# Last stage of a graph kernel: the shift on GpSimd, the stores issued by SyncE

### What does this kernel compute?

```python
ax = _spmm(vals, rows, cols, x, n)
ax = alph * _spmm(vals, rows, cols, ax, n)
f = ax - x
f = jnp.nan_to_num(f, nan=0.0, posinf=100000.0, neginf=-100000.0)
return jnp.clip(f, -10.0, 10.0)
...
x = _layernorm(x + _L1_gnn_ref(...), axis=-1)
```

### What was edited?

GpSimd makes the shift of a block after the difference of the block three later, in two operations. SyncE issues the store of a block after the loads of the block eight later. The difference has four places instead of two, and GpSimd waits for the clip of four blocks earlier.

```diff
@@ -209,7 +210,7 @@
         same_a = carve(P, 2, G, P)
         again()
         fh, fa, fo = (carve(P, RING, CH * D) for _ in range(3))
-        fv, fpos, fneg = (carve(P, 2, CH * D) for _ in range(3))
+        fv, fpos, fneg = carve(P, RING, CH * D), carve(P, 2, CH * D), carve(P, 2, CH * D)
         fstat, fmv, fscale = carve(P, 2, CH, 6), carve(P, RING, CH, 2), carve(P, RING, 3, CH)
         key = sb("key", [KB, 2])
         count = sb("count", [P, 2, G])
@@ -252,8 +253,8 @@
         n_mm, n_sq, n_hd = (sem(n) for n in ("n_mm", "n_sq", "n_hd"))
         n_xin, n_hout = sem_ring("n_xin"), sem_ring("n_hout")
         f_in, f_out = sem_ring("f_in"), sem_ring("f_out")
-        f_diff, f_sum, f_stats, f_var, f_sd, f_recip, f_scale, f_done, f_clip, f_first = (
-            sem(n) for n in ("f_diff", "f_sum", "f_stats", "f_var", "f_sd", "f_recip", "f_scale", "f_done", "f_clip", "f_first"))
+        f_diff, f_sum, f_stats, f_var, f_sd, f_recip, f_minus, f_scale, f_done, f_clip, f_first = (
+            sem(n) for n in ("f_diff", "f_sum", "f_stats", "f_var", "f_sd", "f_recip", "f_minus", "f_scale", "f_done", "f_clip", "f_first"))
         block = ctx.enter_context(nc.Block())
 
         @block.sync
@@ -404,7 +405,17 @@
                     sp.wait_ge(f_first, done(b - RING))
                     load_h(b, r)
                 sp.dma_start(fa[:, r, :].rearrange("p (c d) -> p c d", c=CH), ax2_rows[:, ds(b * CH, CH), :]).then_inc(f_in[r], 16)
-            over(sp, NB, load)
+                if not (isinstance(b, int) and b < STORED):
+                    store_out(*last_of(b, r, k, STORED)[0:2])
+
+            def store_out(b, r):
+                hold(f_done, done(b))
+                sp.dma_start(out_rows[:, ds(b * CH, CH), :], fo[:, r, :].rearrange("p (c d) -> p c d", c=CH)).then_inc(f_out[r], 16)
+            over(sp, NB, load, peel=2)
+            for b in range(NB - STORED, NB):
+                store_out(b, b % RING)
+            for r in range(RING):
+                sp.wait_ge(f_out[r], 16 * turns(r))
 
         @block.gpsimd
         def _(pool):
@@ -481,9 +492,20 @@
 
             def difference(b, r, k):
                 pool.wait_ge(f_in[r], 32 * (k + 1))
-                after(pool, f_clip, done(b - 2))
-                nc.gpsimd.tensor_tensor(fv[:, r % 2, :], fa[:, r, :], fh[:, r, :], ALU.subtract).then_inc(f_diff, 1)
+                after(pool, f_clip, done(b - RING))
+                nc.gpsimd.tensor_tensor(fv[:, r, :], fa[:, r, :], fh[:, r, :], ALU.subtract).then_inc(f_diff, 1)
+                if not (isinstance(b, int) and b < 3):
+                    shift(b - 3, (r - 3) % RING)
+
+            def shift(b, r):
+                pool.wait_ge(f_var, done(b))
+                nc.gpsimd.tensor_tensor(fscale[:, r, 2, :], zero[:, 0:CH], fmv[:, r, :, 0], ALU.subtract).then_inc(f_minus, 1)
+                pool.wait_ge(f_recip, done(b))
+                pool.wait_ge(f_minus, done(b))
+                nc.gpsimd.tensor_tensor(fscale[:, r, 2, :], fscale[:, r, 2, :], fscale[:, r, 1, :], ALU.mult).then_inc(f_scale, 1)
             over(pool, NB, difference)
+            for b in range(NB - 3, NB):
+                shift(b, b % RING)
 
         @block.scalar
         def _(act):
@@ -605,24 +627,14 @@
                                                scale=fscale[:, r, 1, c:c + 1], bias=fscale[:, r, 2, c:c + 1])
                 ins.then_inc(f_done, 1)
 
-            def store_out(b, r):
-                act.wait_ge(f_done, done(b))
-                act.dma_start(out_rows[:, ds(b * CH, CH), :], fo[:, r, :].rearrange("p (c d) -> p c d", c=CH)).then_inc(f_out[r], 16)
-
             def last(b, r, k):
                 peeled = b if isinstance(b, int) else NB
                 act.wait_ge(f_var, done(b))
                 nc.scalar.activation(fscale[:, r, 0, :], fmv[:, r, :, 1], ACT.Sqrt, bias=eps[:, 0:1]).then_inc(f_sd, 1)
                 if peeled >= 1:
                     result(b - 1, (r - 1) % RING, k if r else k - 1)
-                if peeled >= 2:
-                    store_out(b - 2, (r - 2) % RING)
-            over(act, NB, last, peel=2)
+            over(act, NB, last)
             result(NB - 1, (NB - 1) % RING, (NB - 1) // RING)
-            for b in (NB - 2, NB - 1):
-                store_out(b, b % RING)
-            for r in range(RING):
-                act.wait_ge(f_out[r], 16 * ((NB - r + RING - 1) // RING))
 
         @block.vector
         def _(dve):
@@ -894,34 +906,25 @@
                 dve.wait_ge(f_sd, done(b))
                 v.reciprocal(fscale[:, r, 1, :], fscale[:, r, 0, :]).then_inc(f_recip, 1)
 
-            def shift(b, r):
-                dve.wait_ge(f_recip, done(b))
-                v.scalar_tensor_tensor(out=fscale[:, r, 2, :], in0=fmv[:, r, :, 0], scalar=-1.0, in1=fscale[:, r, 1, :],
-                                       op0=ALU.mult, op1=ALU.mult).then_inc(f_scale, 1)
-
             def last(b, r, k):
 
                 peeled = b if isinstance(b, int) else NB
                 q = r % 2
                 dve.wait_ge(f_diff, done(b))
                 after(dve, f_sum, done(b - 2))
-                v.tensor_scalar(fpos[:, q, :], fv[:, q, :], 0.0, 10.0, ALU.max, ALU.min)
-                v.tensor_scalar(fneg[:, q, :], fv[:, q, :], 0.0, -10.0, ALU.min, ALU.max).then_inc(f_clip, 1)
+                v.tensor_scalar(fpos[:, q, :], fv[:, r, :], 0.0, 10.0, ALU.max, ALU.min)
+                v.tensor_scalar(fneg[:, q, :], fv[:, r, :], 0.0, -10.0, ALU.min, ALU.max).then_inc(f_clip, 1)
                 if peeled >= 1:
                     statistics(b - 1, (r - 1) % RING)
                 if peeled >= 2:
                     inverse(b - 2, (r - 2) % RING)
                 if peeled >= 1:
                     moments(b - 1, (r - 1) % RING)
-                if peeled >= 2:
-                    shift(b - 2, (r - 2) % RING)
             over(dve, NB, last)
             statistics(NB - 1, (NB - 1) % RING)
             inverse(NB - 2, (NB - 2) % RING)
             moments(NB - 1, (NB - 1) % RING)
-            shift(NB - 2, (NB - 2) % RING)
             inverse(NB - 1, (NB - 1) % RING)
-            shift(NB - 1, (NB - 1) % RING)
 
         @block.tensor
         def _(pe):
```

More of the change, by code:

```diff
@@ L19 @@
 RING = 4
+STORED = 8
 AHEAD = 4
@@ L202, in program @@
         hring, hsc = sb("hring", [P, RING, G * D]), sb("hsc", [P, RING, G * D])
-        carve, again = arena("late", 10000)
+        carve, again = arena("late", 10600)
         xn = carve(D + 1, RING, 2 * EB)
```

### What did one profiled run look like?

One profiled execution on the slowest core, in us unless ns is written; L12 is line 12 of the kernel. 1 busy time (PEld: TensorE's weight loads), 2 busy tenths in 40 slices (PEclk: granted clock), 3 DMA queues, 4 the chain that ended last, 5 costly groups with the idle time before them and its releaser, 6 DMA issues.

```text
span 3263.8 us, 50020 instructions
## 1 busy us (share of the span) xinstructions
PE 2283.3 (70%) x12152; PEld 1856.9 (57%) x12152; DVE 1656.8 (51%) x6519; ACT 810.5 (25%) x2165; POOL 2495.1 (76%) x2066
## 2 busy tenths in 40 slices
PE   6777766777776666565564876776777677664998
PEld 5655555555554555555553876766767677661333
DVE  6676666666666444444442433333333333323998
ACT  3454444444442000000000000000000000002999
POOL 7777777777777888888888877778877878786443
PEclk8677777687776555555555877777777777776999
DMA  7777776776775555555554545545454554544897
GB/s 211 205 217 210 205 205 203 207 216 205 204 204 170 89 90 87 88 88 88 89 90 82 132 102 105 109 107 111 97 106 99 108 109 100 107 75 116 292 296 254
DMA packets 410483, 479.41 MB, mean 147 GB/s; under 512 B 164354, under 2 KB 253058, under 8 KB 410434
## 3 DMA queue, kind: packets, MB, share of 16 engines
q1 hardware_dynamic: 216946, 311.68, 32.8%
q0 software_dynamic: 150144, 64.19, 19.5%
q10 hardware_dynamic: 43344, 103.04, 8.3%
HBM read 298.26 MB, written 180.40 MB: 147 GB/s over the span
## 4 chain that ended last, share of the span: by engine, by line
POOL 55%; issue 20%; PE 9%; DMA 8%; DVE 5%; ACT 1%; SPq 0%; DVEq 0%; ACTq 0%; POOLq 0%
POOL early L438 19%; POOL ax L445 18%; POOL axe L445 11%; POOL hd L454 7%; DMA axe<-sums,addi_a 4%; DMA ax<-sums,addi_b 3%; PE pD L1039 1%; PE pQ L962 1%; DVE late L883 1%; PE pQ L1059 1%; PE pX L1061 1%; PE pX L1062 1%; PE pQ L1061 1%; PE pX L1059 1%; PE pQ L1062 1%
## 5 line engine op out<-in xcount | busy, mean ns | idle before, releaser
L438 POOL DMA_INDIRECT early<-in_x,gidx x782 | 759.3, 971 | 238.7 <-issue 237.1
L445 POOL DMA_INDIRECT ax<-sums,addi_b x391 | 616.4, 1577 | 132.9 <-issue 115.5
L445 POOL DMA_INDIRECT axe<-sums,addi_a x391 | 610.4, 1561 | 119.7 <-issue 107.3
L1039 PE MATMUL pD<-vals,early 128*128 128x64 f32 x1960 | 331.9, 344 | 311.6 <-ACT sums L591 311.2
L591 ACT ACTIVATE sums<-pD 128x256 f32<-128x256 f32 x196 | 75.1, 383 | 1862.1 <-DMA ax<-sums,addi_b 1116.4
L1039 PEld LDWEIGHTS pD<-vals,early 128*128 128x128 f32 x1960 | 318.4, 256 | 331.6 <-issue 331.6
L1017 PE MATMUL pB<-ident,middle 128*64 128x128 f32 x3136 | 463.3, 319 | 30.3 <-DMA middle<-axe 30.3
L454 POOL DMA_INDIRECT hd<-hsc,sput x391 | 381.9, 977 | 120.0 <-issue 114.9
L1017 PEld LDWEIGHTS pB<-ident,middle 128*64 128x64 f32 x3136 | 439.9, 166 | 39.4 <-issue 30.5
L852 DVE SCALAR_TENSOR_TENSOR early<-srow,scolf,pQ 128x128 f32<-128x128 int32 (+3 forms) x392 | 197.8, 541 | 506.1 <-PE pD L1039 506.1
L1039 PE MATMUL pD<-vals,late 128*128 128x64 f32 x784 | 190.2, 424 | 276.9 <-ACT sums L591 275.1
(11 more groups left out here) (119 smaller groups left out, 3285.8 us busy)
## 6 DMA issues: line engine op xcount, KB each, us to landing
srow<-in_src_row SPq DMA_DIRECT2D x294, 256.0 KB, 4.0
middle<-axe SPq DMA_DIRECT2D x392, 128.0 KB
axe<-zero ACTq DMA_DIRECT2D x96, 512.0 KB
late<-in_xt SPq DMA_DIRECT2D x98, 256.0 KB, 5.9
hd<-late SPq DMA_DIRECT2D x98, 256.0 KB, 2.1
ax<-zero ACTq DMA_DIRECT2D x98, 256.0 KB
keep<-nf_row SPq DMA_DIRECT2D x196, 128.0 KB, 3.2
late<-hd SPq DMA_DIRECT2D x98, 256.0 KB, 3.1
```

What stands on the lines that cost most here:

```text
L438: nc.gpsimd.indirect_dma_start(rows[:, r, g % G, half_row:half_row + D], None, x, at(gidx[:, b * 2 * G + g:b * 2 * G + g + 1])).then_inc(p ...
L445: nc.gpsimd.indirect_dma_start(table_, at(addi[ph][:, col:col + 1]), sums[:, b % 2, g, :], None, compute_op=ALU.add).then_inc(into, 16)
L1039: ins = nc.tensor.matmul(half(pD, q)[:, i * D:(i + 1) * D], lhs, vals[:, q, j * D:(j + 1) * D], start=(j == i), stop=(j == js[-1]))
```

### How long did it take before?

| | |
|---|---|
| median of three runs | 3264.91 us (3264.84 to 3266.68) |
| the profiled execution's own time | 3265.53 us |
| its span | 3263.8 us |
| busy in the span | PE 2283.3 us, DVE 1656.8 us, ACT 810.5 us, POOL 2495.1 us |
| busy from 3160 to 3200 us | PE 40.00, DVE 38.91, ACT 39.21, POOL 19.04 us |
| DMA in that stretch | 0.90 busy, 296 GB/s |

### What happened to the run time?

The kernel now needs 2.0% more time.

The kernel after took 3328.42 us (3328.23 to 3333.07) beside 3264.88 us (3262.68 to 3266.68) for the kernel before on the same chip. The ratio is 1.0198, with a 95% interval from 1.0184 to 1.0212: 63.5 us more.

What follows compares the result with a forecast made beforehand. TensorE was taken to bound the last stage at 2.62 us a block. The sum was 3264.9 - 2 for lighter engines + 2 for late stores, about 3265 us; forecast 3265.5 us, between 3259 and 3280.

Steps and rivals of the forecast that it cites:

- What it adds can be hidden: Last stage: GpSimd, busy 19.1 of 40 us, has room for two operations on eight numbers a block; stores may go later.
- whether the shift would be ready in time: Last stage: reciprocal comes about 0.8 us ahead of the old shift, leaving time for one small operation before ScalarE needs it.
- The pace of TensorE stays: Last stage: no matmul is taken away, so TensorE keeps 91 or 92 instructions in 40 us, 2.62 us a block.
- Lighter VectorE and ScalarE, 1 to 3 us of gain: Last stage: less work there gives 92 instead of 91 matmul instructions and closes small early gaps; 2 us in the sum.
- Stores eight blocks behind, 5.7 us to land: SyncE's store starts about 2.2 us after the matmul; 5.7 us remain for landings of 3.9 us, or 4.3 for loads.
- The 2 us that the sum put down for late stores: Last stage: stores that now and then come late were to add 2 us to the total.
- a shared queue that runs out of room: Last stage: loads and stores share one queue, landings exceed 5.7 us, 0.15 us more a block, 3280 us; chance of slower 0.30.

### Why was the prediction wrong?

The forecast was 3265.5 us, between 3259 and 3280; the changed kernel took 3328.42 us.

**Main cause.** GpSimd's difference (128x512, 1.27 us) and VectorE's clip hold each other up: a clip that starts while the difference runs doesn't end before it has ended. The change ties the difference to the reciprocal, since GpSimd makes it right behind the shift, so in nearly every block it starts ahead of the first clip, by 0.1 to 0.6 us, most often 0.36 us. The clip then lasts 1186 ns instead of 420 ns, VectorE becomes the bound, and a block takes 0.67 us longer (3.29 us instead of 2.62 us by the matmul instructions in 40 us): 63.5 us over the 98 blocks. Two runs show it from both sides. With the difference of the changed kernel made to wait for the previous block's clip, nothing else altered, the kernel took 3256.98 us against 3259.83 us of before, with the clips back at 0.39 to 0.43 us. With the old kernel's difference made to wait for the reciprocal, and no work moved to GpSimd, it took 3316.01 us; there VectorE's shift was held, 797 ns instead of 180 ns.

**"What it adds can be hidden. GpSimd works 19.1 of 40 us, and two operations on eight numbers a block fit."** This step failed. The time fits: with the difference moved under the statistics GpSimd did all of it, 24.7 of 40 us busy, without loss. But the busy share doesn't say when the long operation runs. The forecast gave GpSimd's part no cost. It looked at whether the shift would be ready in time, and never at what the wait for the reciprocal does to the difference queued behind it. The shift on GpSimd alone, with two places and ScalarE's stores, took 3328.47 us, which is the whole loss.

**"The pace of TensorE stays."** It held only while VectorE kept its 38.8 of 40 us. VectorE had 1.2 us of room in 40, which is 0.08 us a block, and 0.77 us a block was put on it. TensorE then made 73 matmul instructions in 40 us instead of 91 or 92. So the sum lacked a term: 0.77 us of hold less 0.08 us of room is 0.69 us a block by estimate, and 0.67 us was measured.

**Lighter VectorE and ScalarE, 1 to 3 us of gain.** The size came out where the hold is absent: with the changed kernel's difference kept off the clip, 93 or 94 instead of 91 or 92 matmul instructions fell into 40 us and the ratio was 0.9991 (0.9981 to 1.0000), about 3 us, at the edge of what can be told. That the lighter engines gave it isn't shown: the kernel before lost some VectorE time to holds of its own (below), and these went too.

**Stores eight blocks behind, 5.7 us to land.** The forecast gave a store issued so late 5.7 us until its place is written again. That account held. In the changed kernel the stores landed in 3.0 us; at the full pace, with the difference kept off the clip, in 4.2 us, and no wait of ScalarE for a store shows. The 2 us that the sum put down for late stores don't show either: with four places and the shift on VectorE the kernel lost 27 us with SyncE's stores and 28 us with ScalarE's. The rival that was named, a shared queue that runs out of room, did not come about: one queue moved 301 GB/s with the DMA engines 0.92 busy, and TensorE was busy for all of the 40 us.

**Four places.** The forecast gave them no price. Alone they cost 28 us (3290.64 us against 3262.71 us). The wait for the clip of two blocks earlier looked like a mere guard of a buffer, but it put more than half of the differences just behind the clips. Without it all of the differences start when a load lands, and VectorE's shift takes 523 ns on average instead of 180 ns. In the full change that price isn't added to the other, as there the reciprocal sets the moment and VectorE has no shift.

**What the trace of before had shown.** The hold is in it, all through the stage. Of the 98 shifts 18 took 0.18 to 1.03 us, where most took 0.13 us, and each of the 18 ended within 0.04 us after a difference; together they took 5 us more. Two of them, with their differences:

```profile
3015.46 1.26 POOL L485 TENSOR_TENSOR late<-late 128x512 f32<-128x512 f32 x1 [2.14 <-DMA late<-ax]
3015.78 0.97 DVE L899 SCALAR_TENSOR_TENSOR late<-late 128x8 f32<-128x8 f32 x1
...
3178.51 1.27 POOL L485 TENSOR_TENSOR late<-late 128x512 f32<-128x512 f32 x1 [2.02 <-DMA late<-ax]
...
3179.20 0.60 DVE L899 SCALAR_TENSOR_TENSOR late<-late 128x8 f32<-128x8 f32 x1
```

The first took 0.97 us instead of 0.13 us, and ended 0.03 us after the difference. Such rows pointed to the hold and to how its length is set; which instruction of VectorE the change would bring beside the difference had still to be worked out.

The Trainium skill's page "SBUF — State Buffer", section "Who interferes with whom", has the rule. VectorE's second pair of SBUF ports is GpSimd's only one; a `tensor_scalar` in a two-port mode, or a VectorE instruction with two SBUF inputs beside a GpSimd instruction that reads SBUF, competes for it; who issues first keeps it for the whole instruction, and "the other **fully blocks** (not throttle)". The traces agree for the clip, a `tensor_scalar` from SBUF to SBUF, which ends 0.27 us behind the difference (1.18 us against 0.42), and for the shift with two SBUF inputs, which ends 0.02 us behind it (0.77 us against 0.13). That the clip ran in a two-port mode no view here shows. They also agree that an instruction outside these forms isn't held: the statistics, read from PSUM, took 1.14 or 1.15 us with the difference under way beside them, and 1.13 or 1.14 us without. The runs show which instructions hold each other and for how long; that the ports are the reason rests on the page.

### What carries over to other kernels?

When work moves to GpSimd, ask which VectorE instructions its long operations will then run beside, and not only whether GpSimd has time. A wait put ahead of a long operation sets its moment for every block, and a deeper ring can take away a wait that kept two engines apart. If the VectorE instruction that would be held is one of the forms held here (a `tensor_scalar` from SBUF to SBUF, or one with two inputs from SBUF), tie GpSimd's long operation to its end, so that it runs under instructions that aren't held, such as the statistics from PSUM. Here that one line took away the loss of about 70 us; beside the kernel before it left 3 us of gain at most.

### What did the runs show of the hardware?

- A held instruction shows no wait on a semaphore. It is seen only as a longer duration than its twin of the same shape (1186 against 420 ns), and as "issue" in the chain.
- The length of the hold follows from the length of what holds, not from the work of the held: an operation on 8 numbers a partition ended 0.02 us after the difference, and one on 512 ended 0.27 us after it.
- The hold goes the other way too: GpSimd's subtraction on eight numbers took 0.39 us when it started beside VectorE's clip, and 0.20 us in the run where it didn't.
- The aggregation of the statistics, with one input from SBUF, kept its mean of 153 ns in all kernels, also where the difference ran beside it.
- Four runs that moved the difference in time lost by how long VectorE was held: 28 us with four places alone (shift held for 0.34 us on average), 27 us with four places and SyncE's stores (the same), 56 us with the difference tied to the reciprocal (shift held for 0.62 us), and 69 us with the shift on GpSimd alone (clip held for 0.77 us).
